# Keeping the sum of the leaving rows in a ring of four residual batches, and asking for the second expert's weights later

**Profiler page.** One profiled execution on the slowest core, in us unless ns is written; L12 is line 12 of the kernel. 1 busy time (PEld: TensorE's weight loads), 2 busy tenths in 40 slices (PEclk: granted clock), 3 DMA queues, 4 the chain that ended last, 5 costly groups with the idle time before them and its releaser, 6 DMA issues. The chain is left out here.

```text
span 991.3 us, 23333 instructions
## 1 busy us (share of the span) xinstructions
PE 931.7 (94%) x6278; PEld 775.7 (78%) x6279; DVE 699.2 (71%) x2386; ACT 501.8 (51%) x1449; POOL 226.0 (23%) x214
## 2 busy tenths in 40 slices
PE   7899999999999999999999999943999999999996
PEld 5677878788887878887887877832888888888885
DVE  4677687688688778778778866735766666666664
ACT  4566667666657658566667667611222222222221
POOL 3435132223132223224222232211001101011011
PEclk9999999999999999999999999975999999999999
DMA  8067446155246335444435335567838487881110
GB/s 285 28 191 247 153 150 214 47 171 187 82 132 210 103 127 175 130 136 135 159 115 169 127 101 186 223 217 298 324 107 332 178 305 283 320 323 48 33 36 6
DMA packets 73785, 168.31 MB, mean 170 GB/s; under 512 B 11435, under 2 KB 33714, under 8 KB 70648
## 3 DMA queue, kind: packets, MB, share of 16 engines
q1 hardware_dynamic: 56448, 146.15, 42.3%
q0 software_dynamic: 8064, 13.26, 4.4%
q10 hardware_dynamic: 9208, 8.21, 2.9%
HBM read 104.00 MB, written 64.55 MB: 170 GB/s over the span
## 5 line engine op out<-in xcount | busy, mean ns | idle before, releaser
L623 ACT ACTIVATE probs<-probs,nmax 125x125 f32<-125x125 f32 (+2 forms) x384 | 188.3, 495 | 12.5 <-DVE nmax L877 12.5
L517 POOL TENSOR_TENSOR raw<-raw,raw_hi 128x512 fp32r<-128x512 f32 x96 | 121.5, 1288 | 250.1 <-DVE nmax L877 250.1
L679 ACT ACTIVATE sg<-gs 128x512 f32<-128x512 f32 x62 | 39.2, 632 | 198.5 <-DVE gs L1095 198.5
L888 DVE TENSOR_SCALAR probs<-probs,rinv 125x125 f32<-125x125 f32 (+2 forms) x384 | 111.5, 347 | 4.5
L579 ACT ACTIVATE aT_hi<-pv 128x375 fp32r<-128x375 f32 x64 | 31.1, 486 | 164.8 <-PE pv L1291 164.8
L1140 PE MATMUL aux<-nT_hi,wq_hi 128*128 128x376 f32 x256 | 96.7, 378 | 1.6 <-DVE nT_lo L772 1.6
L1291 PE MATMUL pv<-probsT,vv 125*64 125x375 f32 (+2 forms) x768 | 95.4, 382 | 1.2 <-ACT probsT L579 1.2
L1140 PE MATMUL aux<-ew,actT_hi 128*128 x496 | 95.7, 291 | 0.9 <-DVE yo L1115 0.9
L566 POOL DMA_INDIRECT out_rows<-yo,ids x31 | 30.2, 974 | 282.1 <-DVE yo L1115 273.3
L1291 PEld LDWEIGHTS pv<-probsT,vv 125*64 125x64 f32 x768 | 49.8, 136 | 52.2 <-issue 41.3
L1140 PE MATMUL aux<-nT_hi,wq_lo 128*128 128x376 f32 x256 | 85.6, 334 | 0.0
(11 more groups left out here) (214 smaller groups left out, 2469.7 us busy)
## 6 DMA issues: line engine op xcount, KB each, us to landing
raw<-in_w SPq DMA_DIRECT2D x96, 256.0 KB, 3.8
expert_w_hi<-raw_hi SPq DMA_DIRECT2D x96, 256.0 KB, 2.6
expert_w_lo<-raw SPq DMA_DIRECT2D x96, 256.0 KB, 3.0
ew<-expert_w_hi SPq DMA_DIRECT2D x8, 3072.0 KB, 10.8
ew<-expert_w_lo SPq DMA_DIRECT2D x8, 3072.0 KB, 10.3
ew<-in_b SPq DMA_DIRECT2D x8, 1024.0 KB, 4.8
xT_in<-in_xT SPq DMA_DIRECT2D x8, 750.0 KB, 5.1
hs<-token_rows ACTq DMA_DIRECT2D x31, 130.0 KB, 2.1
```

Of the source, the lines that this page charges most:

```text
L517: pool.tensor_tensor(raw[:, i, :].bitcast(F32R), raw[:, i, :], raw_hi[:, i, :].bitcast(F32), ALU.subtract).then_inc(chunk_lo_made, 1)
L623: last = nc.scalar.activation(s, s, ACT.Exp, bias=nmax[:, h % 4, t:t + 1], scale=-1.0, accum_out=rsum[:, h % 4, t:t + 1])
L679: nc.scalar.activation(sg[:, j, :], gs[:, j, :], ACT.Sigmoid).then_inc(gated, 1)
L888: last = V.tensor_scalar(s, s, rinv[:, h % 4, t:t + 1], None, ALU.mult)
```

**Timings so far.**

| what | value |
|---|---|
| time, median of 3 (lowest to highest) | 991.22 us (991.22 to 996.6) |
| the profiled execution: its own time, its span | 993.0 us, 991.3 us |
| busy share of TensorE, VectorE, ScalarE, GpSimd | 94%, 71%, 51%, 23% |
| TensorE idle for the first slot's rows | 16.04 us |
| load of a high half of an expert, median to landing | 10.8 us |
| load of a slot's rows to `xs`, median to landing | 2.4 us |

**Reference program.**

```python
h = _L0_tok_ref(x, conv_w, conv_b, ln_gamma, ln_beta)
h = h + _L0_attn_ref(_layernorm(h), W_qkv, W_out)
h = h + _L0_ffn_ref(_layernorm(h), router_w, router_b, w1, b1, w2, b2)
...
# in _L0_ffn_ref:
top1 = jnp.argmax(softmax(x @ router_w + router_b))
h = x @ w1[i] + b1[i]
a, g = jnp.split(h, 2, axis=-1)
y = (a * sigmoid(g)) @ w2[i] + b2[i]
out = out + jnp.where(top1 == i, y, 0)
```

**Patch.** The residual becomes a ring of four batches. `out2` is added into it in place, the second norm reads it from there, and ScalarE copies the sum into `rowbuf` (at step 3 of the next iteration); the wait for the rows of the batch before moves to ScalarE's copy and to the normalising at step 4. GpSimd's scatter also waits for the copy. Both halves of expert 1's weights are asked for once the first slot's rows are in `xs`; before, its first half was asked for once the attention was done.

```diff
+H_RING = 4
...
-        h1 = sb("h1", [TP, 2 * NT * D])
+        h1 = sb("h1", [TP, H_RING * NT * D])
...
             sp.wait_ge(pv_done, B * NP)
-            load_halves(1, (0,))
-
             ready(0)
             sp.wait_ge(xs_landed[0], 16)
-            load_halves(1, (1,))
+            load_halves(1, (0, 1))
             load_biases(1)
...
                     pool.wait_ge(pads_sent, (E + SPARE) * 16)
+                    pool.wait_ge(h_copied, nth(b - 1, 1, 0))
                     pool.wait_ge(pos_made, nth(b - 1, 1, 0))
...
+            def rows_h(bb):
+
+                ac.wait_ge(out2_taken, nth(bb, NT, NT - 1))
+                if not (isinstance(bb, int) and bb == 0):
+                    ac.wait_ge(rows_sent, bb * (NT * 16))
+                copy(rowbuf[:, :, D:2 * D], h1[:, bass.ds((bb % H_RING) * (NT * D), NT * D)]
+                     .rearrange("p (t n) -> p t n", t=NT)).then_inc(h_copied, 1)
...
                     for un in units_of(places[2], rels):
                         take(un, b)
+                    if p == 3 and -1 in rels:
+                        rows_h(b - 1)
...
                 elif kind == "out2":
 
-                    if index == 0:
-
-                        if not (isinstance(bb, int) and bb == 0):
-                            ve.wait_ge(rows_sent, bb * (NT * 16))
-                    o = (bb % 2) * (NT * D) + index * D
+                    h = h1[:, bass.ds((bb % H_RING) * (NT * D) + index * D, D)]
                     ve.wait_ge(out1_taken, nth(bb, NT, index))
-                    V.tensor_tensor(rowbuf[:, index, D:2 * D], src[0:TP, 0:D], h1[:, bass.ds(o, D)], ALU.add)\
-                        .then_inc(out2_taken, 1)
+                    V.tensor_tensor(h, src[0:TP, 0:D], h, ALU.add).then_inc(out2_taken, 1)
                     ve.wait_ge(out2_taken, nth(bb, NT, index))
-                    V.bn_stats(st6[:, 2, index, :], rowbuf[:, index, D:2 * D]).then_inc(stats_out, 1)
+                    stand_alone(ve)
+                    V.bn_stats(st6[:, 2, index, :], h).then_inc(stats_out, 1)
...
                         ve.wait_ge(rstd_out, nth(b - 1, 1, 0))
-                        normalise(rowbuf, lambda t: rowbuf[:, t, D:2 * D], 2).then_inc(normed_out, 1)
+                        if not (isinstance(b, int) and b == 1):
+                            ve.wait_ge(rows_sent, (b - 1) * (NT * 16))
+                        normalise(rowbuf, lambda t: h1[:, bass.ds(((b - 1) % H_RING) * (NT * D) + t * D, D)], 2)\
+                            .then_inc(normed_out, 1)
```

More of the change, by code:

```diff
@@ L270, in tower @@
         place_step, token_made = sem("place_step"), sem("token_made")
+        h_copied = sem("h_copied")
         waits_passed = sem("waits_passed")
@@ L779, in take @@
                 elif kind == "out1":
-                    h = h1[:, bass.ds((bb % 2) * (NT * D) + index * D, D)]
+                    h = h1[:, bass.ds((bb % H_RING) * (NT * D) + index * D, D)]
                     V.tensor_tensor(h, src[0:TP, 0:D], h, ALU.add).then_inc(out1_taken, 1)
                 elif kind == "out2":
-                    if index == 0:
-                        if not (isinstance(bb, int) and bb == 0):
-                            ve.wait_ge(rows_sent, bb * (NT * 16))
-                    o = (bb % 2) * (NT * D) + index * D
+                    h = h1[:, bass.ds((bb % H_RING) * (NT * D) + index * D, D)]
                     ve.wait_ge(out1_taken, nth(bb, NT, index))
-                    V.tensor_tensor(rowbuf[:, index, D:2 * D], src[0:TP, 0:D], h1[:, bass.ds(o, D)], ALU.add)\
-                        .then_inc(out2_taken, 1)
+                    V.tensor_tensor(h, src[0:TP, 0:D], h, ALU.add).then_inc(out2_taken, 1)
                     ve.wait_ge(out2_taken, nth(bb, NT, index))
-                    V.bn_stats(st6[:, 2, index, :], rowbuf[:, index, D:2 * D]).then_inc(stats_out, 1)
+                    stand_alone(ve)
+                    V.bn_stats(st6[:, 2, index, :], h).then_inc(stats_out, 1)
                 elif kind == "logits":
@@ L832, in scale @@
                 for t in range(NT):
-                    last = V.scalar_tensor_tensor(out=h1[:, bass.ds((bb % 2) * (NT * D) + t * D, D)], in0=z[:, t, :],
+                    last = V.scalar_tensor_tensor(out=h1[:, bass.ds((bb % H_RING) * (NT * D) + t * D, D)], in0=z[:, t, :],
                                                   scalar=rstd[:, 0, t:t + 1], in1=bet[0:TP, :],
@@ L941, in emit @@
                         ve.wait_ge(rstd_made, nth(b + 1, 2, 1))
-                        normalise(n1, lambda t: h1[:, bass.ds(((b + 1) % 2) * (NT * D) + t * D, D)], 1)\
+                        normalise(n1, lambda t: h1[:, bass.ds(((b + 1) % H_RING) * (NT * D) + t * D, D)], 1)\
                             .then_inc(normed, 1)
@@ L952, in emit @@
                         for t in range(NT):
-                            V.bn_stats(st6[:, 1, t, :], h1[:, bass.ds(((b + 1) % 2) * (NT * D) + t * D, D)])\
+                            V.bn_stats(st6[:, 1, t, :], h1[:, bass.ds(((b + 1) % H_RING) * (NT * D) + t * D, D)])\
                                 .then_inc(stats_made, 1)
```

**Forecast.** The prediction took one serial chain between the phases, from the last batch's rows to TensorE's start on the experts, as the bound. Sum: 991.2 - 4.1 - 0.3 + 1.2 = 988.0 us, range 984.5 to 991.5.

**Outcome.** New time over old: 0.9979, so close to no change.

The changed kernel takes 990.47 us, median of 20 executions, against 992.52 us for the kernel before, also 20. The ratio is 0.9979, with a 95% interval of 0.9971 to 0.9988: 2.1 us faster (0.0021 x 992.5), between 1.2 and 2.9 us. The profiled execution has a span of 988.4 us, before 991.3 us.

The account below looks back on a forecast made before the run.

Parts of the forecast that it names:

- The ring takes VectorE's wait out of the chain, 4.1 us.: Between the phases: VectorE's sums and statistics no longer wait for batch 6's rows to leave the row buffer; gain 4.1 us.
- The load traffic costs the last rows only 0.3 us.: Last rows' way to the first slot: freeing the DMA engines of expert 1's first half gains only 0.3 us.
- A new stall of 1.2 us ahead of the second expert.: Ahead of expert 1's first slot: about 49.3 us to readiness against 48.16 us until TensorE arrives, a 1.2 us loss.
- its two terms, 10.8 and 38.35 us: From asking for expert 1's first half to readiness: 10.8 us for it, 38.35 us for what followed, about 49.3 us.
- ScalarE's copy costs nothing in the loop.: In the loop over batches: the 125x768 copy, estimated at 0.9 us, falls into ScalarE's idle time; priced at zero.

**Why the prediction was right in direction and wrong in its shares and size.**

The prediction was 988.0 us, 3.2 us under 991.2 us; measured were 990.47 us against 992.52 us, 2.1 us less (1.2 to 2.9). The main cause of the measured outcome: the first expert slot starts 5.2 to 5.6 us earlier after phase one (27.16 and 27.49 us after its end in two traces of the changed kernel, 32.71 us before), and TensorE then loses 1.4 to 1.9 us of that waiting to be told that the weights of expert 1 (the second expert) are ready. That the second number is a loss is shown by telling it earlier, with the rest of the change as it was: the kernel then took 0.996 of the time before (4.0 us less), the whole change beside it 0.9983. By the medians, 989.13 and 990.64 us, this alone is worth 1.5 us.

- *The ring takes VectorE's wait out of the chain, 4.1 us.* Right for the execution from which it was read: TensorE waits 4.33 us for the last normalised rows where it waited 8.27 us, 3.9 us less. But that execution was a slow one here: from the last scatter of batch 6 until the engine that waited for its rows went on it took 7.87 us, in the other five traces 6.8 to 7.4 us. In the one other trace with this wait on the path (the two-batch residual kept, the loads put off) TensorE waited 7.23 us, and against that the ring takes away 2.9 us. Nor is it the ring's own gain. With the ring alone, the loads of expert 1 asked for as before, the kernel was 1.5 us slower than before (ratio 1.0015, 1.0003 to 1.0026), and its first slot started when it had before.
- *The load traffic costs the last rows only 0.3 us.* This is the step that failed. With it, putting the load off was a net loss of 0.9 us (0.3 won, 1.2 lost), and the whole gain was the ring's. It was sized where the scatter stood before, late in the traffic, and against the same slow 7.87 us; with 6.8 to 7.4 us the same subtraction gives 0.8 to 1.3 us. Without expert 1's first half beside it the landing took 6.3 us instead of 7.49 us, 1.2 us; and once the ring had moved the scatter 4.1 us earlier, deep into the traffic, it took 11.20 us in one trace with the early load, against 5.97 us without it, 5.2 us. The two parts don't add up: each alone gained nothing (1.0015 for the ring, 1.0005 for the late load), both together 2 us. The late load is what lets the ring's gain through. The Trainium skill says, in "DMA: Bandwidth & Descriptors", section "Issuing engines are not separate DMA queues", that transfers started from different engines run on the same 16 DMA engines and interleave there. The trace agrees: a scatter issued by GpSimd nearly doubles its time beside SyncE's loads, with the DMA engines at 1.01 and 0.93 of their time.
- *A new stall of 1.2 us ahead of the second expert.* Right in mechanism, too small: 1.44 and 1.93 us with the whole change, 2.20 us with nothing but the loads put off. The forecast put 49.3 us between asking for expert 1's first half and the message that expert 1 is ready (its two terms, 10.8 and 38.35 us, add up to 49.15); in these three traces it was 49.8 to 50.1 us. The sum had ended where the first bias load of expert 2 is asked for, and the message follows the second. The loads hardly differ among the three; what differs is when TensorE gets there. In the trace with 1.44 us it took 5.19 us from the first slot's weight products to the transposes for the second slot, at a granted clock of 0.51, in those with 1.93 and 2.20 us 4.59 and 4.58 us at 0.59 (4.63 us at 0.59 before). TensorE had stood idle for 14.8 to 16.0 us ahead of the first slot's transposes in these four.
- *ScalarE's copy costs nothing in the loop.* Right: 0.84 us each, and from the first scatter of batch 0 to that of batch 5 388.57 us before and 388.70 us after.

In size: the forecast time stood on 991.2 us, the median of three executions, where the median of 20 is 992.5 us; that is 1.3 us of the 2.5 us by which 988.0 us was missed. Counted from the end of phase one, the two traces of the changed kernel end 3.2 and 3.1 us earlier than the one before, the very gain that was forecast. That is luck: the terms were off to both sides, 1.2 us for 0.3 us of traffic and 1.4 to 1.9 us for 1.2 us of stall, with a longer first slot in one of the two traces.

The times say 2.1 us, and the missing 1.1 us stays open. Part of it may be that the trace before shows an execution in which batch 6's rows left 0.5 to 1.0 us later than in the other five, on the path; one trace of that kernel doesn't show how often this happens. The rest would lie at the start: phase one ended at 652.81 and 653.13 us in the two traces with TensorE's clock granted at 1.00 between 10 and 15 us (before, and one of the changed kernel) and at 653.81 to 655.33 us in the four with 0.50, one of them without the ring. From the first scatter of batch 0 on, it took 470.7 to 470.9 us to the end of phase one in all six, so the ring costs nothing there; whether it costs anything ahead of that, the traces don't decide, since two executions of one kernel differ by 2.2 us.

**What to carry to other kernels.**

When a step on the critical path ends in a transfer, read what else is on the DMA engines at the time to which you move it, not at the time it has now: work that you bring forward may run into traffic that it used to come behind. A load that is put off to clear the way has its own deadline; follow the whole row of loads behind it to the signal that is waited for. And give that signal when the data is there, not after the next loads have been asked for: here that alone was worth 1.5 to 2.3 us, about as much as the change (2.1 us).

**What the runs showed of the hardware.**

A scatter of three tiles by GpSimd, 2 KB to a row, landed 6.0 to 6.4 us after its last issue in the four traces where expert 1's load came later, 7.49 us after it at the tail of that load's traffic and 11.20 us after it in the middle of the traffic (one trace each). Issuing it 3.2 us earlier within that traffic did not bring its rows earlier: they were seen 23.9 us after the load had been asked for, where it had been 23.5 us.

With the ring alone the rows were seen at 682.49 us, some 2.5 us after the DMA engines had fallen almost idle (0.07 of their time from 680 to 684 us): there the end of the traffic on the engines was not yet the end of the wait. In the other traces it was 1.5 us or less.

Between 10 and 15 us after the start of the program, one execution of the changed kernel had TensorE's clock granted at 1.00 (2.4 GHz) and another at 0.50 (1.2 GHz). The two ended phase one 2.2 us apart.
